# Projections from a features-first x, with centred weights and merged K and Q products, in a pre-LN block of linear attention and ternary FFN

## The edit

- The host also hands over x features-first (`xT`). The projections read a split of this raw x; the mean is taken out of the weights instead (`mean_of_weight`, `centre_weight`), and rstd is multiplied in at the eviction. The transposes of y and their evictions are gone; y itself is still made, split and used for `sum_kx`.
- For batches 2 and 3 K and Q are projected by products of 512 columns, one tile of tokens to a bank (`project_kq`), with one eviction for both (`bias_kq`). Two of these tiles stand at the end of the loop pass before.
- For batches 1 to 3 GpSimd adds up the four tiles of k (`add_tiles_of_k`), and one fp32 product with ones makes the sum.
- The decay of k moves from VectorE's eviction to ScalarE's relu, one instruction for each tile.
- Order: Wk and Wq are loaded first, in two transfers; the scales of the ternary weights are found later; `round_weight(2)` stands behind `norm2(0)`; the order of the loop is another.

```diff
+def tokens_last(x):
+
+    return x.reshape(BATCHES, P, T, DH, P).transpose(0, 4, 3, 2, 1).reshape(BATCHES, P, DH, SEQ)
...
+            sp.dma_start(wkq_raw[:, :, 0:D], wkq[:, :, 0:D]).then_inc(wk_in, 16)
+            sp.dma_start(wkq_raw[:, :, D:2 * D], wkq[:, :, D:2 * D]).then_inc(wq_in, 16)
             load_x(0, 0, x0_in[0])
             load_x(0, 1, x0_in[1])
-            sp.dma_start(wkq_raw[:], wkq[:]).then_inc(wkq_in, 16)
+            for d in range(DH):
+                sp.dma_start(xT_raw[:, 0, d], xT[0][:, d]).then_inc(xT0_in[d], 16)
+            sp.dma_start(bias_all[:, B_K:B_O], bias[B_K:B_O].partition_broadcast(P)).then_inc(bkq_in, 16)
             sp.dma_start(cst[:], const[:]).then_inc(cst_in, 16)
-            sp.dma_start(bias_all[:], bias.partition_broadcast(P)).then_inc(bias_in, 16)
+            sp.dma_start(bias_all[:, B_O:B_END], bias[B_O:B_END].partition_broadcast(P)).then_inc(bo_in, 16)
             sp.dma_start(wu_raw[:], w_up[:]).then_inc(ffn_in[0], 16)
+            sp.dma_start(wvo_raw[:], wvo[:]).then_inc(wvo_in, 16)
...
+            def low_of_weight(n):
+
+                c = part(n)
+                pool.wait_ge(s_w_hi, n + 1)
+                nc.gpsimd.tensor_tensor(w_lo[:, :, c], wkq_raw[:, :, c], w_hi[:, :, c].bitcast(F32),
+                                        ALU.subtract).then_inc(s_w_lo, 1)
+
+            def low_of_xT(b):
+                pool.wait_ge(s_xT_hi, b * DH + DH)
+                nc.gpsimd.tensor_tensor(xT_lo[:], xT_raw[:, b], xT_hi[:].bitcast(F32), ALU.subtract).then_inc(s_xT_lo, DH)
...
+            def add_tiles_of_k(b):
+
+                pool.wait_ge(s_k_relu, b * 2 + 2)
+                nc.gpsimd.tensor_tensor(k_pair[:], k[:, 0:2], k[:, 2:4], ALU.add).then_inc(s_k_pair, 1)
+                pool.wait_ge(s_k_pair, b)
+                nc.gpsimd.tensor_tensor(k_tiles[:], k_pair[:, 0], k_pair[:, 1], ALU.add).then_inc(s_k_tiles, 1)
...
+            low_of_weight(0)
             pool.wait_ge(filled, 1)
             rstd_and_shift(0)
-
-            pool.wait_ge(cst_in, 16)
-            pool.wait_ge(bias_in, 16)
-            pool.wait_ge(s_y, 2)
-            for t in range(T):
-                last = nc.gpsimd.tensor_scalar(decayed_bk[:, t], bk_all, decay[:, t:t + 1], 0.0, ALU.mult, ALU.add)
-            last.then_inc(bk_decayed, 1)
+            low_of_weight(1)
+            pool.wait_ge(bo_in, 16)
+            x_and_bias(0)
+            low_of_k(0)
             low_of_y(0)
-            low_of_k(0)
+            round_weight(0, wu_raw)
+            round_weight(1, wg_raw)
+            low_of_xT(1)
             rstd_and_shift(1)
-            round_weight(0, wu_raw)
-            x_and_bias(0)
-            round_weight(1, wg_raw)
             rstd(var2, rstd2, s_var2, s_rstd2, 0)
-            low_of_y(1)
 
             def ffn_and_attention(b):
                 low_of_hidden(0, b)
-                if b == 0:
-                    low_of_k(1)
+                low_of_y(b + 1)
                 low_of_hidden(1, b)
-                if b:
-                    low_of_y(b + 1)
+                low_of_k(b + 1)
+                add_tiles_of_k(b + 1)
                 low_of_hidden(2, b)
-                if b:
-                    low_of_k(b + 1)
                 x_and_bias(b + 1)
                 low_of_hidden(3, b)
                 if b + 2 <= LAST:
+                    low_of_xT(b + 2)
+                low_of_hidden(4, b)
+                if b + 2 <= LAST:
                     rstd_and_shift(b + 2)
-                low_of_hidden(4, b)
                 low_of_hidden(5, b)
...
+                    wait_k(act, b, j)
+                    for t in range(2 * j, 2 * j + 2):
+                        last = nc.scalar.activation(k_hi[:, t], k[:, t], ACT.Relu, scale=decay[:, t:t + 1])
+                    last.then_inc(s_k_hi, 1)
+                    for t in range(2 * j, 2 * j + 2):
+                        last = nc.scalar.activation(k[:, t], k[:, t], ACT.Relu, scale=decay[:, t:t + 1])
+                    last.then_inc(s_k_relu, 1)
...
             nc.scalar.activation(silu_first[:], minus_half[:, 0:1], ACT.Silu)
-            act.wait_ge(wkq_in, 16)
-            high_of_weight(0, wk_raw, wkT_hi)
-            high_of_weight(1, wq_raw, wqT_hi)
-            high_of_yT(0)
+            high_of_weight(0)
+            high_of_xT(0)
+            high_of_weight(1)
+            act.wait_ge(cst_in, 16)
+            high_of_k(0)
             high_of_y(0)
+            copy_ksum(0)
             sum_abs(0, wu_raw)
-            high_of_k(0)
+            copy_kxT(0)
             sum_abs(1, wg_raw)
-            copy_ksum(0)
-            norm1(1)
-            copy_kxT(0)
             sign_weight(0, quT)
             high_of_qz(0)
             high_of_m(0)
-            high_of_yT(1)
+            high_of_xT(1)
+            sign_weight(1, qgT)
             sum_abs(2, wd_raw)
-            high_of_y(1)
-            sign_weight(1, qgT)
+            norm1(1)
             sign_weight(2, qdT)
             high_of_y2T(0)
...
+            def centre_weight(n):
+
+                c = part(n)
+                dve.wait_ge(s_wmean, n + 1)
+                nc.vector.tensor_tensor(wkq_raw[:, :, c], wkq_raw[:, :, c],
+                                        attn_ps[n][:, 0:D].unsqueeze(1).broadcast_to([P, DH, D]), ALU.subtract).then_inc(s_wc, 1)
...
+            def bias_kq(t, b):
+
+                dve.wait_ge(s_kqps, (b - 2) * T + t + 1)
+                nc.vector.scalar_tensor_tensor(kq[:, t], attn_ps[t % 2][:], rstd1[:, t:t + 1], bkq_all,
+                                               ALU.mult, ALU.add).then_inc(s_kq, 1)
...
+            dve.wait_ge(x0_in[0], 16)
+            tile_stats(0, stats1, range(0, 2))
+            centre_weight(0)
+            centre_weight(1)
+            dve.wait_ge(x0_in[1], 16)
+            tile_stats(0, stats1, range(2, 4))
             norm1_var(0)
-            low_of_weight(0, wk_raw, wkT_hi, wkT_lo)
+            low_of_xT0()
+            dve.wait_ge(bkq_in, 16)
+            dve.wait_ge(s_rstd1, 1)
+            bias_k(0)
             norm1(0)
-            low_of_weight(1, wq_raw, wqT_hi, wqT_lo)
-            low_of_yT(0)
-            dve.wait_ge(bk_decayed, 1)
-            bias_k(0)
+            bias_q(0)
+            dve.wait_ge(cst_in, 16)
+            normalise_q(0)
             find_scale(0)
-            norm1_stats(1)
-            norm1_var(1)
-            dve.wait_ge(bias_in, 16)
-            bias_q(0)
-            normalise_q(0)
+            mask_kv(0)
             find_scale(1)
...
             low_of_qz(0)
             low_of_m(0)
-            low_of_yT(1)
+            norm1_stats(1)
+            norm1_var(1)
             add_attention(0)
             norm2_var(0)
             find_scale(2)
             chained(nc.vector.tensor_scalar(out_scale[:], ug_scale[:], scale[:, 2:3], 1.0 / HID_SCALE, ALU.mult, ALU.mult))
+            norm2(0)
             round_weight(2, wd_raw)
-            norm2(0)
             low_of_y2T(0)
+            dve.wait_ge(s_rstd1, 2)
             bias_k(1)
...
+            def mean_of_weight(n):
+
+                for d in range(DH):
+                    last = mm(attn_ps[n][:, 0:D], mean_of[:], wkq_raw[:, d, part(n)], start=d == 0, stop=d == DH - 1)
+                last.then_inc(s_wmean, 1)
...
+            def project_kq(t, b):
+
+                ps, tok = attn_ps[t % 2], part(t, P)
+                if t >= 2:
+                    pe.wait_ge(s_kq, (b - 2) * T + t - 1)
+                else:
+                    pe.wait_ge(s_resid, (b - 1) * 2 + 2 - t)
+                pe.wait_ge(s_xT_lo, b * DH + DH)
+                for d in range(DH):
+                    mm(ps[:], xT_hi[:, d, tok], w_hi[:, d], start=d == 0, stop=False)
+                    mm(ps[:], xT_hi[:, d, tok], w_lo[:, d], start=False, stop=False)
+                for d in range(DH):
+                    last = mm(ps[:], xT_lo[:, d, tok], w_hi[:, d], start=False, stop=d == DH - 1)
+                last.then_inc(s_kqps, 1)
...
             def sum_k(b):
                 ksum_at = ksum_ps[b][:, D:2 * D]
 
                 if b:
-                    pe.wait_ge(s_q, b * 2 + 1)
+                    wait_q(pe, b, 0 if b == 1 else 1)
+                if b:
+                    pe.wait_ge(s_k_tiles, b)
+                    mm(ksum_at, ones[:], k_tiles[:], start=True, stop=True).then_inc(s_ksumps, 1)
+                    return
...
+            pe.wait_ge(mean_filled, 1)
+            pe.wait_ge(wk_in, 16)
+            mean_of_weight(0)
+            pe.wait_ge(wq_in, 16)
+            mean_of_weight(1)
             keep_warm(WARM_PRODUCTS[1])
-            pe.wait_ge(s_var1, 1)
-            keep_warm(WARM_PRODUCTS[2])
-            pe.wait_ge(cst_in, 16)
+            pe.wait_ge(s_w_lo, 1)
+            project_k(0)
+            pe.wait_ge(s_w_lo, 2)
+            project_q(0)
             pe.wait_ge(filled, 1)
-            turn_y(0)
-            pe.wait_ge(w_lo, 1)
-            project_k(0)
-            sum_scale(0)
```

(148 more changed lines are left out.)

95 lines of the change are left out of this document (48 added, 47 removed).

## What the kernel has to compute

```python
# x: (4, 512, 256) fp32; 16 heads of 16
def attention(x):                       # on layernorm(x)
    Q = relu(x @ Wq.T + bq) * decay     # decay[n] = exp(-n / 512)
    K = relu(x @ Wk.T + bk) * decay
    V = x @ Wv.T + bv
    KV = einsum('bhnd,bhne->bhde', K, V)
    Z = 1 / (einsum('bhnd,bhd->bhn', Q, K.sum(axis=2)) + 1e-6)
    return (einsum('bhnd,bhde->bhne', Q, KV) * Z) @ Wo.T + bo
def ffn(x):                             # on layernorm(x)
    wu, wg, wd = (ternary(w) for w in (W_up, W_gate, W_down))   # clip(round(w / mean|w|), -1, 1) * mean|w|
    return (silu(x @ wu.T) * (x @ wg.T)) @ wd.T
x = x + attention(layernorm(x))
x = x + ffn(layernorm(x))
```

## Where the time went without the edit

| what | value |
|---|---|
| median of 3 runs | 188.3 us (186.6 to 190.08) |
| profiled execution | 186.74 us, span 184.5 us |
| TensorE busy | 166.8 us (90%) |
| VectorE, ScalarE, GpSimd busy | 126.5 us (69%), 92.5 us (50%), 81.0 us (44%) |
| chain that ended last, by engine | TensorE 70%, VectorE 20%, DMA 3%, ScalarE 2% |
| mean granted TensorE clock | 0.961 of full |

### One profiled run, no edit

The page is one execution under the profiler, slowest core; times in us unless marked ns, Lnnn a source line. Parts: engine busy times, 40 slices in busy tenths (PEclk is TensorE's granted clock), DMA queues, the critical chain, the costliest instruction groups (busy, mean ns, idle before and its releaser), DMA issues.

```text
span 184.5 us, 2832 instructions
## 1 busy us (share of the span) xinstructions
PE 166.8 (90%) x1100; PEld 123.2 (67%) x1100; DVE 126.5 (69%) x248; ACT 92.5 (50%) x150; POOL 81.0 (44%) x70
## 2 busy tenths in 40 slices
PE   6979945974999989989999999899999999899992
PEld 2369934962577778565889777557987786555661
DVE  1568997586819976877759957867449678753363
ACT  3279753915465234449833252389532425356450
POOL 2278961043098605322799122505990133225410
PEclk9999995597899999999999999999999999999999
DMA  5999400000000000002000000002000000020003
GB/s 163 316 424 422 164 0 0 2 0 0 4 0 0 0 0 5 0 0 114 4 2 2 0 4 0 0 10 107 0 0 4 0 0 0 4 114 0 0 0 114
DMA packets 2460, 9.11 MB, mean 49 GB/s; under 512 B 272, under 2 KB 400, under 8 KB 2064
## 3 DMA queue, kind: packets, MB, share of 16 engines
q1 hardware_dynamic: 2448, 8.95, 12.9%
HBM read 6.85 MB, written 2.10 MB: 48 GB/s over the span
## 4 chain that ended last, share of the span: by engine, by line
PE 70%; DVE 20%; DMA 3%; ACT 2%; issue 1%; DVEq 1%; POOL 1%; SPq 0%
PE up L937 8%; PE gate L937 7%; PE up L943 7%; PE gate L943 7%; PE down L960 6%; PE down L961 6%; DVE y L574 5%; DMA wkq_raw<-in_wkq_dram 3%; DVE qz L621 2%; PE bank_a L817 2%; DVE q_ksum L612 2%; DVE hid L674 2%; PE bank_b L920 1%; PE bank_a L909 1%; DVE q_sum L615 1%
## 5 line engine op out<-in xcount | busy, mean ns | idle before, releaser
L360 POOL TENSOR_TENSOR hid_lo<-hid,hid_hi 128x512 f16<-128x512 f32 x27 | 31.7, 1174 | 62.0 <-ACT hid_hi L473 62.0
L674 DVE SCALAR_TENSOR_TENSOR hid<-silu,hid_scale,gate 128x512 f32<-128x512 f32 x31 | 23.1, 746 | 19.6 <-PE gate L943 13.2
L466 ACT ACTIVATE silu<-up,up_scale 128x512 f32<-128x512 f32 x32 | 22.0, 686 | 26.6 <-PE up L943 25.9
L960 PE MATMUL down<-qdT,hid_hi 128*128 128x256 f16 x128 | 29.3, 273 | 0.0
L961 PE MATMUL down<-qdT,hid_lo 128*128 128x256 f16 x128 | 29.2, 273 | 0.0
L473 ACT CAST hid_hi<-hid 128x512 f16<-128x512 f32 x31 | 19.2, 619 | 19.6 <-DVE hid L674 19.5
L326 POOL TENSOR_TENSOR rstd<-var,minus_half 128x4 f32<-128x4 f32 x8 | 12.1, 1518 | 26.1 <-DVE var L569 26.1
L937 PE MATMUL up<-y2T_hi,quT 128*128 128x512 f16 x64 | 19.6, 387 | 0.4 <-ACT y2T_hi L462 0.4
L937 PE MATMUL gate<-y2T_hi,qgT 128*128 128x512 f16 x64 | 19.4, 386 | 0.0
L943 PE MATMUL up<-y2T_lo,quT 128*128 128x512 f16 x64 | 19.0, 379 | 0.0
L943 PE MATMUL gate<-y2T_lo,qgT 128*128 128x512 f16 x64 | 19.0, 379 | 0.0
(11 more groups left out here) (191 smaller groups left out, 377.8 us busy)
## 6 DMA issues: line engine op xcount, KB each, us to landing
x_all<-in_x_dram SPq DMA_DIRECT2D x3, 512.0 KB, 15.4
out_dram<-x_all SPq DMA_DIRECT2D x3, 512.0 KB, 2.6
wu_raw<-in_w_up_dram SPq DMA_DIRECT2D x1, 1024.0 KB, 9.4
wg_raw<-in_w_gate_dram SPq DMA_DIRECT2D x1, 1024.0 KB, 12.1
wd_raw<-in_w_down_dram SPq DMA_DIRECT2D x1, 1024.0 KB, 14.7
x_all<-in_x_dram SPq DMA_DIRECT2D x2, 256.0 KB, 3.1
wkq_raw<-in_wkq_dram SPq DMA_DIRECT2D x1, 512.0 KB, 5.6
wvo_raw<-in_wvo_dram SPq DMA_DIRECT2D x1, 512.0 KB, 12.6
```

Source lines behind the costliest of these rows:

```text
L360: nc.gpsimd.tensor_tensor(hid_lo[:, i], hid[:, i], hid_hi[:, i], ALU.subtract).then_inc(s_hid_lo, 1)
L466: nc.scalar.activation(silu[:, e % 2], up_ps[e % 2][:], ACT.Silu, scale=up_scale[:]).then_inc(s_silu, 1)
L674: nc.vector.scalar_tensor_tensor(hid[:, e % HID_BUFS], silu[:, e % 2], hid_scale[:], gate_ps[e % 2][:], ALU.mult, ALU.mult).then_inc(s_hid, 1)
L960: mm(ps, hid_hi[:, e % HID_BUFS, tok], qdT[:, e], start=e == 0 and t % 2 == 0, stop=False, skip_group_check=True)
```

## Forecast, written ahead of the run

The prediction took TensorE to bound the kernel from 46 us on. From 188.3 us it took a net loop gain of 3.0 us (6.8 less work, 3.8 new waits) and added 0.2 us of prologue: 185.5 us, range 181.5 to 190.

## Timing with the edit

The edit cost 9.9% of the run time.

| | before | after |
|---|---|---|
| median | 187.45 us (186.24 to 190.08, 4 runs) | 205.47 us (204.55 to 206.0, 4 runs) |
| ratio | | 1.099, 95% interval 1.091 to 1.107 |
| span of the profiled execution | 184.5 us | 203.4 us |

The account below looks back on a forecast made before the run.

Parts of the forecast that it names:

- That TensorE bounds the loop: Loop, from 46 us on: TensorE busy 31.67 of 33.00 us, so work taken off it counts unless a new wait replaces it.
- The work taken off TensorE: Loop: transposes of y 2.2 us, sums of k 3.6 us, merging K and Q 1 us; 6.8 us less work.
- the merging: Loop, K and Q projected together: same columns with fewer weight loads, an estimated 0.5 us a batch, 1 us.
- The term for the sums of k: Loop, three batches: sums cost 2.5 + 1.9 = 4.4 us; three fp32 products at 0.25 us each leave 3.6 us gain.
- A transpose of y: Loop: the transposes of one y cost 1.1 us; those of batches 2 and 3 go, 2.2 us.
- The new waits: Loop: sum of k waits for two GpSimd additions (1.9 us) and TensorE arrives earlier; 1 to 1.5 us a pass, 3.8 us.
- The prologue: Before the loop: earlier projection and shorter norm2 against later rounding and sign of W_down; 0.2 us longer in all.
- The projection: Prologue: can start some 2 us earlier, since no transpose and eviction precede it.
- The normalising: Prologue: gets 1.5 to 2 us earlier.
- kvT: Prologue: began at 26.84 and moves little, since sum_kv waits for the first scale, now found after the normalising.
- The last term: Prologue's end: norm2 about 1.8 us shorter, but rounding of W_down and its sign before y2T's eviction add about 2.5 us.
- The way to the other side: Whole kernel: GpSimd's chain costs 3 us a pass, late scales 3 us in the prologue; 193.5 us; slower by over 2%: 0.14.

## Looking back

### Why the prediction was wrong

Forecast were 185.5 us, in a range from 181.5 to 190 us, with a chance of 0.14 for slower by over 2%. Measured were 205.5 us, 9.9% slower than the kernel before.

**The main cause.** The loop waits for a chain that runs over ScalarE, GpSimd and VectorE, and the change made this chain longer while it took work off TensorE in front of its end. In the three passes TensorE was idle for 17.3 us instead of 3.3 us, for hid_lo, the low part of a hidden tile (10.8 us, 1.8 us of it in the last FFN), the added-up tiles of k (3.6 us) and qz (3.5 us). With the sum of k given back to TensorE and the two GpSimd additions taken out, the kernel took 197.9 us instead of 205.5 us; with the old order of the loop as well, 192.8 us. So 7.6 us are the additions as they stand here (7.1 us by the ratios) and 5.1 us the new order. Which of the moves of the order makes the 5.1 us was not separated.

Only part of the 7.6 us is waiting for the sum. Half of it lies in the first pass (47.5 us, and 43.6 us without the additions), in which TensorE never waited for the added-up tiles. There the next addition of GpSimd (xb), which stands behind them, ran beside VectorE's mean and held it up for 2 us ahead of q_ksum; TensorE then waited 1.9 us for qz and had a granted clock of 0.61 for the next 4.4 us. Without the additions this wait is gone and the clock stayed at 1.00 there.

**That TensorE bounds the loop** was right for the kernel before: it was busy for 31.67 of 33.00 us in a stretch of the loop. It was not a property that stays. TensorE came to the sum of k only 1.0 us after the low part of k (k_lo) was ready, so what was taken off it in front of that point beyond 1.0 us could only become a wait, as long as k_lo came no earlier. It came later: 15.4 us into the pass instead of 14.5 us, and the two additions stood behind it. The prediction treated the work taken off as gain everywhere.

**The work taken off TensorE** was forecast as 6.8 us and was less. No row stood behind its estimates of 0.25 us for an fp32 product and 0.5 us a batch for the merging. The term for the sums of k used busy times of overlapping products (4.4 us for three sums). By start to start a 256-column product is 0.12 us, so eight are 0.96 us, and the fp32 product takes 0.32 us: 1.9 us saved in three batches, not 3.6. A transpose of y is 0.11 us, eight are 0.9 us, not 1.1. A merged 512-column product is 0.23 us against 2 x 0.12 us, 0.25 us for a batch, not 0.5. That makes 4.2 us by the same sum.

**The new waits**, forecast as 1 to 1.5 us a pass, 3.8 us in all, are the step that failed: TensorE's idle time in the three passes grew by 14.0 us. The mechanism was named (additions of 1.9 us behind y_lo and k_lo on GpSimd, and a TensorE that arrives earlier); the additions measured 1.28 + 0.73 = 2.0 us. Its size was missed in three ways.

- Only the sum of k was counted. The prediction noted that GpSimd does y_lo, k_lo and the additions before a later hid_lo, but put no wait on the down products. The largest wait, 10.8 us, is at the down products for hid_lo, at two places. Some 6 us are at down(1), which had been behind `sum_kx` and now stands ahead of up_gate(3), while ScalarE does y_hi and the relus of k, and GpSimd y_lo, ahead of the second hidden tile. The other 4.2 us are at down(7), the last of an FFN: its hidden tile now stands behind the norm on VectorE. Putting the earlier down products back on TensorE alone did not help (207.9 us): the wait moved to the sum, 14.6 us in three passes, and the 4.2 us at down(7) stayed. A place in an engine's order that waits is a symptom where a chain behind it is what is late.
- The projections of tiles 0 and 1 moved to the pass before. They had filled TensorE's time while the chain ran. By this account the front of the pass could not get shorter, and the end of the pass before got 2.8 us longer (12 products of 0.23 us); this move was not tried alone.
- The clock was left out. Behind some waits TensorE was slow: with the down products put back it waited 5.5 us and then had a granted clock of 0.51 for 6 us; behind the 1.9 us for qz in the first pass of the kernel after it was 0.61, but behind 1.8 us at the sum in a later pass 1.00. In the kernel after the first pass had 0.88 on average, against 0.97. The Trainium skill, in "TensorE: Matmul & The Clock Gate", section "What's actually happening", says that a TensorE that was idle is granted 1.2 GHz and a busy one 2.4 GHz; the granted clock here agrees with it.

That it is the slack and not the additions as such is shown from two sides. In the kernel before, with all its projections and transposes in front of the sum, the same additions left waits of 1.2 us at a clock of 1.00, and the kernel took 190.3 us against 188.1 us, 1.4% more. With all operations of the change but the old order of the loop, TensorE waited 1.0 us for k_lo itself when there were no additions, and 3.6 us for the added-up tiles with them; there the additions cost 6.0 us at the least (198.8 against 192.8 us).

**The prologue**, forecast as 0.2 us longer, was 0.5 us longer, and this is luck in part, as errors cancelled. The projection began 1.3 us earlier (10.32 against 11.63 us), where some 2 us were forecast. The normalising was to get 1.5 to 2 us earlier and got later: q_ksum began at 20.19 instead of 19.51 us and took 2.95 instead of 1.22 us, since the norm ahead of it (3.99 us) and q_ksum itself now ran beside operations of GpSimd. So qz, which ran undisturbed as forecast (1.23 instead of 2.71 us), began 2.0 us later (25.28 against 23.30 us). kvT was to move little and began 1.8 us later (28.68 against 26.84 us), held by the first scale, but took 0.44 instead of 1.77 us. The last term came as forecast: the norm of batch 0 took 1.38 instead of 3.25 us without a GpSimd addition beside it, and the rounding of W_down and its sign put 2.4 us more between it and the eviction of y2T (about 2.5 us forecast). With the rounding ahead of the norm again (in a kernel with the old order and the sum of k on TensorE), the way from the variance to y2T took 6.2 us instead of 7.8 us, and the ratio fell from 1.034 to 1.012.

**The way to the other side**, a sum of k, a normalising and a qz late by 3 us a pass and scales that hold the prologue for 3 us, with 193.5 us as its time, had the right direction and the right engine. It was 12 us short: it had neither the waits for hid_lo nor a loss of clock, gave TensorE all of the 6.8 us, and its 3 us in the prologue were 0.5 us.

**What stays open.** With the additions out, the old order of the loop and the old place of the rounding, 1.2% (some 2 us) is left. The relu of k by tile (eight instructions of ScalarE, some 3.4 us against 2.3 us a batch) and the split of xT on GpSimd (2.4 us a batch) are still in it, and so is the merging of K and Q: the last eviction with k in it began 11.9 us into the second pass in the old order, against 10.0 us in the kernel before, where K was projected ahead of Q. None of the three was tried alone.

### What to carry to other kernels

Before work is taken off the busiest engine, look for the next point in its order where it waits for a chain of the others, and measure how late it comes there: in front of that point only this slack can be gained, and work moved from there to behind it lengthens the end and need not shorten the front. An addition on a slow engine is priced by the slack at its consumer, not by its duration: the same 2.0 us cost 0.7 us a pass (2.1 us over three) in one order and 2.5 us a pass (7.6 us over three) in the other. Test an order by putting back all of it and not the place that waits, since a wait put off can come back at the next semaphore, longer (14.6 us at the sum instead of 3.6 us), and may cost clock too.

### What was not expected of the hardware

The operation q_ksum (VectorE, 128x1024, two inputs in SBUF) took 1.21 us where GpSimd was idle (in the second pass, with the sum of k on TensorE), 1.94 us in that pass of the kernel before and 3.22 us in the kernel after, where it started 0.25 us after a GpSimd addition of 2.40 us: 2.0 us more, so it waited for nearly all of it. A multiplication on VectorE of 128x4 took 2.20 us beside the same addition and 0.17 us without it:

```profile
65.55 2.41 POOL L408 TENSOR_TENSOR xb<-x_all,bias_all 128x1024 f32<-128x1024 f32 x1
```

```profile
65.79 2.20 DVE L624 TENSOR_SCALAR minus_mean<-mv 128x4 f32<-128x4 f32 x1
```

The Trainium skill, in "SBUF — State Buffer", section "Who interferes with whom", says that VectorE and GpSimd share a pair of ports as an exclusive lock, so that an operation of VectorE with two SBUF inputs waits for a GpSimd one that reads SBUF if that one came first, and that a tensor_scalar can run in a mode that takes both ports and waits likewise; these durations agree with it. So in the second pass the delay of 2 us by the additions also shifted the addition of xb onto q_ksum, from where it had ended before q_ksum began (98.3 against 98.96 us).
